# A four-layer gated cross-attention and expert kernel: expert weights loaded in halves on SP's queue, one behind the maxima of each unit, instead of as whole matrices on ScalarE's queue

### Which function is being tuned?

```
x = x + tanh(g_xattn[0]) * L0_xattn(layernorm(x), ctx, mask)     # causal, key mask
x = x + tanh(g_ffn[0])   * L0_ffn(layernorm(x))                  # base layer + 8 low-rank experts
x = x + tanh(g_xattn[1]) * L1_xattn(layernorm(x), ctx)           # strictly causal
x = x + tanh(g_ffn[1])   * L1_ffn(layernorm(x))                  # 64 experts, top 8: wg, wu, wd
x = x + tanh(g_xattn[2]) * L2_xattn(layernorm(x), ctx, mask)     # key mask
x = x + tanh(g_ffn[2])   * L2_ffn(layernorm(x))                  # 14 experts, top 1: w1, w2
x = x + tanh(g_xattn[3]) * L3_xattn(layernorm(x), ctx)           # causal
x = x + tanh(g_ffn[3])   * L3_ffn(layernorm(x))                  # self-attention, then 8 experts, top 2: w1, w2
```

### What was edited?

ACT no longer issues the expert loads. SP issues them in halves: half matrix j of the layer goes out right behind the maxima of unit j, on SP's queue. Stage 0 has 6 halves (1056 KB each), stage 2 has 4 (896 KB) and stage 3 has 4 (512 KB). POOL's wait counts the halves instead of the matrices. The bytes, the places in `wf` and the place of POOL's wait are as before. A half takes half the columns of all 128 partitions.

```diff
-def load_experts(nc, st, sp, l, dr):
-
-    for i, k in enumerate(("wg", "wu", "wd") if l == 1 else ("w1", "w2")):
-        n = MOE[l]["cols"]
-        sp.dma_start(st["wf"][:, i * n:(i + 1) * n], dr[f"L{l}_{k}"]).then_inc(st["wsem"][l], 16)
+def expert_halves(l):
+
+    return 2 * MOE[l]["mats"]
+
+
+def load_expert_half(st, sp, l, j, dr):
+
+    k = (("wg", "wu", "wd") if l == 1 else ("w1", "w2"))[j // 2]
+    n = MOE[l]["cols"] // 2
+    sp.dma_start(st["wf"][:, j * n:(j + 1) * n], dr[f"L{l}_{k}"][:, j % 2 * n:(j % 2 + 1) * n]).then_inc(
+        st["wsem"][l], 16)
...
-                if m == 0 and first_unit > 0:
-                    load_experts(nc, st, act, layer, dr)
...
-                    pool.wait_ge(wsem, 16 * MOE[layer]["mats"])
+                    pool.wait_ge(wsem, 16 * expert_halves(layer))
...
                 if n >= 6 and n % 4 == 2:
                     maxima((n - 6) // 4)
+                    if first_unit > 0 and (n - 6) // 4 < expert_halves(layer):
+                        load_expert_half(st, sp, layer, (n - 6) // 4, dr)
```

### What did one profiled run look like?

How to read it: one execution, slowest core, us unless ns; L and a number is a source line. 1 busy time by engine, 2 the same in 40 slices (tenths; PEclk the granted TensorE clock), 3 DMA queues, 4 the chain that set the end, 5 groups by cost and what they waited for, 6 DMA issues and landing times. The chain is left out here.

```text
span 1299.6 us, 29076 instructions
## 1 busy us (share of the span) xinstructions
PE 987.3 (76%) x10092; PEld 503.4 (39%) x10092; DVE 874.6 (67%) x1801; ACT 673.6 (52%) x1316; POOL 454.9 (35%) x572
## 2 busy tenths in 40 slices
PE   3678857888479999999757786281788677785997
PEld 2334544545334444444322245260444432233342
DVE  4668745887668677676669977163778678963453
ACT  2157612477245555555418861160367427873886
POOL 3105301453235555555503531305003101211886
PEclk9879958899789999999879995595889987996999
DMA  7731202310044444444271100211611051101332
GB/s 216 255 133 36 62 1 76 107 52 3 1 101 131 130 134 124 129 122 133 64 259 39 35 2 9 83 61 34 228 36 36 2 164 34 35 2 29 100 94 73
DMA packets 110893, 109.34 MB, mean 84 GB/s; under 512 B 16139, under 2 KB 86995, under 8 KB 109747
## 3 DMA queue, kind: packets, MB, share of 16 engines
q1 hardware_dynamic: 107460, 92.32, 24.0%
q10 hardware_dynamic: 2288, 13.31, 2.8%
q0 software_dynamic: 1024, 2.10, 0.6%
HBM read 83.83 MB, written 23.53 MB: 83 GB/s over the span
## 5 line engine op out<-in xcount | busy, mean ns | idle before, releaser
L762 ACT ACTIVATE work<-ps 128x384 f32<-128x384 f32 (+1 forms) x640 | 303.8, 533 | 167.2 <-PE ps L618 106.4
L861 DVE TENSOR_REDUCE bmax<-ps 128x6 f32<-128x768 f32 (+1 forms) x320 | 335.6, 1056 | 61.2 <-PE ps L596 46.1
L1669 POOL TENSOR_TENSOR work<-Ks,work 128x512 f16<-128x512 f32 x196 | 227.1, 1159 | 167.5 <-ACT work L1757 162.1
L1682 PE MATMUL ps<-ao,wf 128*128 128x512 f16 x984 | 249.0, 385 | 8.1 <-DVEq L1781 4.3
L1805 DVE TENSOR_TENSOR Ks<-ps,Qs 128x512 f32<-128x512 f32 x192 | 132.7, 692 | 55.5 <-ACT ps L1749 43.7
L607 PE MATMUL ps<-Qs,Ks 32*128 32x256 f16 x640 | 122.5, 291 | 55.7 <-issue 20.7
L1698 PE MATMUL ps<-work,wf 128*128 128x512 f16 x588 | 159.2, 380 | 2.5 <-POOL work L1669 2.5
L899 POOL TENSOR_SCALAR mx<-bmax 128x16 f16<-128x16 f32 x80 | 25.0, 313 | 373.3 <-DVE bmax L867 220.2
L640 PE MATMUL ps<-work,V 128*9 128x256 f32 (+1 forms) x2560 | 155.6, 363 | 0.0
L1682 PEld LDWEIGHTS ps<-ao,wf 128*128 (+1 forms) x984 | 89.3, 99 | 141.5 <-issue 44.9
L1749 ACT ACTIVATE work<-ps 128x512 f32<-128x512 f32 x132 | 78.9, 598 | 115.7 <-PE ps L1682 110.2
(11 more groups left out here) (256 smaller groups left out, 1538.1 us busy)
## 6 DMA issues: line engine op xcount, KB each, us to landing
Qs<-scrC SPq DMA_DIRECT2D x256, 128.0 KB, 3.0
Qs<-scrQ SPq DMA_DIRECT2D x40, 256.0 KB, 3.1
Ks<-scrK SPq DMA_DIRECT2D x40, 256.0 KB, 3.4
Qs<-scrC SPq DMA_DIRECT2D x32, 256.0 KB, 3.2
scrK<-work SPq DMA_DIRECT2D x60, 128.0 KB, 2.2
scrQ<-work SPq DMA_DIRECT2D x60, 128.0 KB, 2.6
Qs<-mxT SPq DMA_DIRECT2D x320, 1.0 KB
wf<-in_L_w ACTq DMA_DIRECT2D x2, 1792.0 KB, 9.5
```

Source lines behind the costliest of these rows:

```text
L762: act.activation(prob[:, g % 8, 0:W1], ps[:, 4 + g % 3, 0:W1], ACT.Exp, scale=float(att["dk"]) ** -0.5).then_inc(exped, 1)
L861: dve.tensor_reduce(bmax[:, n // 4 % 2, 2 * (n % 4):2 * (n % 4) + 2, 0:NB], ps[:, b0:b0 + 2, 0:W1].rearrange("p i (n w) -> p i n w", n=NB) ...
L1669: pool.tensor_tensor(hparts[:, (m + r) % 4, 1, :], weighted(m + r), hparts[:, (m + r) % 4, 0, :], ALU.subtract).then_inc(second, 1)
L1682: ins = pe.matmul(out, weight_parts(which, wpart, j), xh[:, xpart, c * CH:(c + 1) * CH], start=(i == 0), stop=(i == 2))
```

### How long did it take before?

| | |
|---|---|
| runs | 1303.82 us median of 3 (1297.41, 1303.82, 1309.24) |
| profiled execution | span 1299.6 us |
| PE, PE weight load | busy 987.3 us (76%), 503.4 us (39%) |
| DVE | busy 874.6 us (67%) |
| ACT | busy 673.6 us (52%) |
| POOL | busy 454.9 us (35%) |
| HBM | 83.83 MB read, 23.53 MB written, 83 GB/s over the span |
| queue q1 (SP), q10 (ACT) | 92.32 MB, 13.31 MB |
| DMAs of maxima, of expert matrices | 320 of 1 KB, 7 of 1024 to 2112 KB |

### What happened to the run time?

Faster: a run takes 1.4% less time than it did.

| | before | changed |
|---|---|---|
| median of the runs | 1303.15 us (1297.41 to 1309.24, 4 runs) | 1284.14 us (1280.46 to 1289.79, 4 runs) |
| span of the profiled execution | 1299.6 us | 1278.4 us |

The ratio of the two is 0.9861, with a 95% interval of 0.982 to 0.9903. In a second set of runs, beside three of the experiments, the changed kernel had a median of 1281.96 us (4 runs) against 1304.82 (8 runs) before: ratio 0.9823 (0.9805 to 0.984). So the medians lie 19 and 23 us apart; 20.5 was forecast, and 1283.3 us as the time.

A forecast was written before the change was run, and what follows sets the result against it. No engine bounds the whole kernel; in loading stages 0, 2 and 3 PE stalls for maxima held up by expert loads. Stalls of 20.5 us, other terms 0, off the 1303.8 median gave 1283.3 us, range 1274 to 1297.

The forecast's parts named there:

- The holes came from the loads: PE's waits for maxima in stages 0, 2 and 3 come from big expert loads in flight on ScalarE's queue.
- The hole in front of 74.51: Stage 0, PE at unit 1: 6.03 us labelled "issue", read as the same wait for maxima held up by the load.
- 6.0 + 6.0 + 5.6 + 2.9 us: Stalls given back: stage 0's first and second holes, stage 2's and stage 3's; sum 20.5 us.
- The clock at zero: PE's clock in the ramps: stage 2 may lose 2.2 us, stages 0 and 3 gain up to 5.4; taken as 0.
- the other signs: Right if L607 waits for maxima under 1 us, and ramps of stages 0 and 3 take 26 to 29 us.
- My comparison with stage 4: Stage 2's ramp less its stall is 29.1 us; stage 4, same form without stall, took 31.28, so 2.2 may be lost.
- The half's time in the queue: SP's queue, stage 0: at most 1.3 us to start plus 2.7 to move, done 4.0 us after issue; cost 0.
- POOL's added wait: POOL before its first split in stage 0: last half has 5.7 us to land, needs 4.0; lateness up to 2 costs nothing.
- Halves standing in front of the maxima as a loss per unit: Rival, chance 0.05: halves hold SP's queue beyond 7.5 us, making PE wait in 14 units; 1317 us.
- Half the gain through a late unit 1: Rival, chance 0.14: stage 0's unit 1 keeps 6 us of hole, stage 2 loses 2.2 to clock; 12.3 us gained, 1291.5.
- Maxima late from their own issues: Rival, chance 0.09: maxima are late from their own 4 x 0.53 us issues; gain under 5 us, 1301.
- The clock giving back 5.4 us on top: Rival, chance 0.12: without holes PE regains 2.4 GHz sooner; 20.5 + 5.4 = 26 us gained, 1278.

The follow-up runs named there:

- act_quarters: Kernel before, with each expert matrix issued in 4 DMAs (shorter packets) on the same ScalarE queue at the same place; 1292.65 us, ratio 0.9917.
- act_halves: Kernel before, with each expert matrix issued in 2 DMAs on the same ScalarE queue at the same place; 1297.23 us, ratio 0.9952.
- sp_all_behind_unit0: Kernel before, with all whole matrices of a layer moved to SP's queue, right behind unit 0's maxima; 1305.0 us, ratio 1.0011.
- sp_matrix_per_unit: Kernel before, with the loads moved to SP's queue, one whole matrix behind each unit's maxima; 1285.73 us, ratio 0.9884.

### Why was the prediction right, point by point?

**The holes came from the loads: right.** Shown by act_quarters and act_halves, in which only the length of the long packets was changed, and with it the number of DMAs. The hole in front of 74.51, which the profile called "issue", was the same thing: it went to 0.53 us with halves on the same queue, and in sp_all_behind_unit0 a 12.36 us hole behind a load is called "issue" as well. A wait on a DMA semaphore need not be named by its DMA in this view.

**6.0 + 6.0 + 5.6 + 2.9 us: right as holes, less so as time.** Of 20.9 us with the 0.36 that was to stay in stage 0, 0.70 or 1.32 stayed. But PE's idle time fell by 16 to 17 us. The largest part of the difference is stage 3: its hole of 2.9 us went, and idle time only fell by 0.4 to 0.9 us (5.59 to 5.14 and 4.67), since PE now waits 1.53 us for ScalarE a little after its first score group there (at 921.70), a wait that the kernel without loads has too (1.50). The kernel before waited 0.17 us at this place, behind the late maxima.

**The clock at zero: right in sum, wrong in each stage.** I took the low clock as 0, between a loss of 2.2 us and a gain of 5.4. What it gave and took did nearly cancel, and that it did was luck: stage 2 gave 2.0 us and not 5.6, stage 3 gave 4.4 to 4.9 and not 2.9, stage 0 11.3 to 13.8 for 12.0. Stage 2's loss of 3.6 us exceeds the 2.2 that was its bound, and its ramp of 32.7 us lies outside the 29 to 31.5 named as a sign of being right (of the other signs, 29.14 us in stage 0 and the wait of 1.32 us miss theirs by little, each in one profile of two). Of the 3.6 us, 3.0 are PE's busy time, which rose from 23.20 to 26.17 us for the same 286 products. Windows of the kernel before, then of the changed one (columns as in rows 8):

```profile
667.20:687.70 20.50, 12.03 (x95) 3.91 (x95) 14.37 (x16) 5.66 (x10) 0.94 (x3) 0.50 0.65 239
687.70:705.50 17.80, 13.10 (x204) 5.02 (x201) 17.02 (x21) 15.11 (x29) 3.91 (x6) 1.00 0.11 32
```

```profile
656.50:680.40 23.90, 18.67 (x158) 6.00 (x156) 19.62 (x22) 11.17 (x20) 0.94 (x4) 0.50 0.52 169
680.40:692.50 12.10, 8.87 (x138) 3.38 (x136) 11.46 (x16) 9.79 (x19) 3.60 (x5) 1.00 0.40 122
```

Before, PE began the scores at 681.21 and had 2.4 GHz back at 687.7, after 6.5 us of full load at 1.2 GHz. In the changed kernel the scores begin at 664.5:

```profile
664.48 0.39 PE L613 MATMUL ps<-Qs,Ks 32*128 32x256 f16 x1
```

and the clock is back at 680.4, after 15.9 us. The hole had lain in the low stretch and hidden a part of it, which is now spent in products at the low clock. The loss itself is steady, 32.70 or 32.71 us in four profiles without the hole (the changed kernel twice, no loads, one matrix per unit); the reason is read from these rows and was not tried by itself. It is no rule either. Stage 3's hole lay in a low stretch too (928 to 952), and there the stretch got shorter, 24 us before and 10.3 in the changed kernel:

```profile
915.90:926.20 10.30, 8.77 (x124) 4.74 (x124) 7.67 (x12) 4.77 (x9) 0.62 (x2) 0.50 0.41 124
```

So stage 3's 4.9 us are almost all shorter products (busy 26.56 to 22.16 us). What the sum lacked is this step: taking a stall away moves the end of the low stretch, by several us and in either direction. Why it moved one way in stage 2 and the other in stage 3 stays open. My comparison with stage 4 saw its sign but took its size from one draw; stage 4's ramp, with nothing changed, was 28.5, 31.3 and 33.3 us in three profiles.

I had also read the clock of stage 0 as low from 50.7 on. The windows of the kernel before put the fall between 52 and 54:

```profile
50.00:52.00 2.00, 0.68 (x11) 0.52 (x12) 2.00 (x3) 0.00 (x0) 0.00 (x0) 1.00 0.82 264
52.00:54.00 2.00, 1.46 (x23) 0.98 (x22) 2.00 (x4) 0.00 (x0) 0.00 (x0) 0.70 1.04 317
```

It is still before the first hole, so what was drawn from it stands.

**The half's time in the queue: too low by 1 to 2 us, without effect on PE.** The prediction had a half done 4.0 us after its issue and landed in about 5. The DMA view of the changed kernel, 50 to 75 us:

```profile
q1 hardware_dynamic: 3375, 5.46, 70.4%
...
wf<-in_L_wg SPq DMA_DIRECT2D x2, 1056.0 KB, 6.0
wf<-in_L_wu SPq DMA_DIRECT2D x2, 1056.0 KB, 5.6
```

Both terms were short. From 57.2 to 65.2 the queue moved 2.17 MB, two halves, in 81.2% of the time, 3.2 us for each and not 2.7; the rest was 1.3 us in the sum and is 3.0 by the 19.0 - 16.1 of sp_all_behind_unit0. It cost PE nothing because unit 1 had room, 5.4 us where 4.0 were reckoned. With whole matrices it showed, as 2.28 us for 1.3.

**POOL's added wait: right in its cost, wrong in its time.** The prediction gave the last half 5.7 us to land and 4.0 that it needs, so no wait at all; POOL waiting for `wf` was even named as a sign of being wrong. POOL did wait. POOL's timeline of the changed kernel, stage 0:

```profile
88.23 0.31 POOL L903 TENSOR_SCALAR mx<-bmax 128x16 f16<-128x16 f32 x1 [4.88 <-DVE bmax L871]
89.54 0.62 POOL L913 CAST whi<-wf 128x528 f16<-128x528 f32 x1 [1.01 <-DMA wf<-in_L_wd]
...
93.92 0.31 POOL L903 TENSOR_SCALAR mx<-bmax 128x16 f16<-128x16 f32 x1 [1.47 <-DVE bmax L871]
```

SP issued the last half at 82.84, and POOL went on at 89.54, 6.7 us later: the same term that was short above. In the second profile the wait is 0.92 us. It cost the kernel nothing because POOL had 2.14 us spare; 1.47 us of idle time is left before the next maxima.

**The rivals.** Halves standing in front of the maxima as a loss per unit: did not happen, and sp_matrix_per_unit shows the room, since even 5.4 us of transfer stops only unit 1. Half the gain through a late unit 1: did not happen with halves; with whole matrices unit 1 was late, by 2.28 us and not 6. Maxima late from their own issues: did not happen, PE goes on at 57.89, 3.57 us after the first of them, as in stage 1 before (3.55). The clock giving back 5.4 us on top: stages 0 and 3 did so in part, stage 2 took it away. All of the load behind unit 0, one edit away, has the kernel back at 1305.

### What carries over to other kernels?

Tiny transfers that an engine waits for should not be in flight together with a large one. Beside it on the other queue they came 2.0, 3.8 and 6.0 us later with rows of 4.2, 8.4 and 16.9 KB; behind it in the same queue they came after all of it (19.0 us). Cut the large load into pieces that are shorter than the spare time between two of the small ones, and issue each right behind the small one, on the same queue; then work out the spare time per unit, and reckon, as here, with some 3 us between the end of the piece's transfer and the use of what stands behind it. And do not count a stall that lies in a stretch of low clock at its length: 5.6 us were worth 2.0 in one stage and 2.9 were worth 4.4 to 4.9 in another. Look which part of a gain is idle time and which is clock.

### What was not expected of the hardware?

**How much the clock of a ramp varies, and what it costs.** Stage 4 was the same in all kernels without changed filler. Its ramp took 28.46 us in the second profile of the changed kernel and 33.31 in the first. Windows of the first, then of the second:

```profile
1045.60:1076.30 30.70, 25.35 (x224) 8.20 (x224) 24.77 (x28) 15.06 (x28) 5.46 (x18) 0.50 0.21 64
```

```profile
1047.50:1061.50 14.00, 10.90 (x91) 3.59 (x91) 13.14 (x16) 4.73 (x9) 2.61 (x9) 0.51 0.30 93
```

At 1.2 GHz for 30.7 us in the one and 14 in the other: 4.85 us of ramp for 17 us more of low clock, 0.29 us per us. The same kernel's stage 1 took 26.11 and 29.12. It is an estimate that five such ramps can part two executions by more than 10 us, and the stretch behind stage 4's ramp varied by 5.7 us besides; single runs of one kernel spread over 12 us.

**More work for PE in the ramp did not bring the clock back sooner.** With one more filler product per step the ramp of stage 1 took 31.27 us (232.35 to 263.62), where the changed kernel's two profiles have 26.11 and 29.12, and the kernel 18 us more. From 229 to 253 PE was busy for 22.1 of 24 us, and the granted clock was 0.51. The Trainium skill ("TensorE: Matmul & The Clock Gate", Part 1) has activity release the throttle; the runs show no gain from filler at this place, and no loss from less of it.
